# First queries and keys projected once for four head pairs, one PSUM pool, and merged narrow scores in an attention and quantised linear kernel

**Profile.** The page is one execution under the profiler, slowest core; times in us unless marked ns, Lnnn a source line. Parts: engine busy times, 40 slices in busy tenths (PEclk is TensorE's granted clock), DMA queues, the critical chain, the costliest instruction groups (busy, mean ns, idle before and its releaser), DMA issues.

```text
span 330.9 us, 5622 instructions; the slowest of 8 cores (326.2 to 330.9 us)
## 1 busy us (share of the span) xinstructions
PE 315.9 (95%) x1982; PEld 190.5 (58%) x1982; DVE 247.1 (75%) x491; ACT 188.6 (57%) x384; POOL 95.1 (29%) x126
## 2 busy tenths in 40 slices
PE   6899999999999999999999999999999899999693
PEld 2367766556656455666555566665555566666462
DVE  6605589999887887798678878876888859646764
ACT  1442332664667776585787668666856458557213
POOL 9830322434242001425100142400003334214332
PEclk9999999999999999999999999999999899999689
DMA  6993265827709100020870000000000000000001
GB/s 93 303 236 99 111 110 118 126 81 105 117 8 129 17 4 0 2 48 4 135 200 2 0 2 1 3 2 2 0 0 3 2 2 0 2 35 32 3 0 63
DMA packets 12700, 18.19 MB, mean 55 GB/s; under 512 B 1792, under 2 KB 6400, under 8 KB 12672
## 3 DMA queue, kind: packets, MB, share of 16 engines
q1 hardware_dynamic: 12672, 17.83, 26.1%
HBM read 8.65 MB, written 3.15 MB: 36 GB/s over the span
## 4 chain that ended last, share of the span: by engine, by line
PE 78%; DVE 13%; POOL 3%; DMA 2%; issue 1%; ACT 1%; SPq 0%; POOLq 0%; DVEq 0%
PE psum L1016 20%; PE psum L1046 20%; PE psum L1067 18%; PE psum L955 6%; PE psum L968 4%; DVE tops L1359 3%; DVE psum L1354 2%; DMA xqT<-in_xq_t 2%; PE psum L981 2%; POOL probs L1495 2%; PE psum L1114 2%; PE psum L1077 1%; PE psum L1144 1%; PE psum L1103 1%; PE psum L1120 1%
## 5 line engine op out<-in xcount | busy, mean ns | idle before, releaser
L1224 ACT ACTIVATE probs<-psum 128x512 f32<-128x512 f32 (+4 forms) x302 | 151.4, 558 | 65.7 <-PE psum L1046 62.5
L1359 DVE TENSOR_REDUCE tops<-psum 128x2 f32<-128x1024 f32 (+1 forms) x104 | 120.8, 1200 | 37.8 <-PE psum L1016 27.1
L1046 PE MATMUL psum<-q_st,k_st 128*128 128x512 f32 (+7 forms) x432 | 109.9, 346 | 0.0
L1016 PE MATMUL psum<-k_st,q_st 126*128 126x512 f32 (+1 forms) x320 | 101.0, 400 | 1.4 <-DVE tops L1359 0.7
L1046 PEld LDWEIGHTS psum<-q_st,k_st 128*128 128x128 f32 x432 | 70.7, 191 | 44.5 <-ACT probs L1224 24.8
L1495 POOL TENSOR_TENSOR probs<-probs,cut 128x256 uint32<-128x256 uint32 x64 | 48.3, 765 | 112.5 <-ACT probs L1224 110.0
L1067 PE MATMUL psum<-probs,v_st 128*17 128x512 f32 (+7 forms) x864 | 74.8, 439 | 2.4 <-POOL probs L1495 2.2
L1354 DVE CUSTOM_DVE_ANT_0 psum<-psum,edge 128x256 f32<-128x256 f32 (+1 forms) x112 | 59.2, 586 | 13.8 <-PE psum L1016 13.7
L1016 PEld LDWEIGHTS psum<-k_st,q_st 126*128 126x128 f32 x320 | 54.2, 189 | 26.2 <-DVE tops L1359 11.8
L1067 PEld LDWEIGHTS psum<-probs,v_st 128*17 128x17 f32 x864 | 17.0, 96 | 28.8 <-ACT probs L1224 12.6
L1474 POOL TENSOR_TENSOR parts_k<-w_fT,parts_k 128x512 fp32r<-128x512 f32 x8 | 10.2, 1277 | 30.9 <-ACT w_fT L1172 30.9
(11 more groups left out here) (86 smaller groups left out, 219.9 us busy)
## 6 DMA issues: line engine op xcount, KB each, us to landing
k_st<-parts_k SPq DMA_DIRECT2D x21, 256.0 KB, 5.8
q_st<-q_parts SPq DMA_DIRECT2D x42, 64.0 KB, 2.6
xT<-in_x_t SPq DMA_DIRECT2D x4, 512.0 KB, 9.1
q_parts<-parts_q SPq DMA_DIRECT2D x4, 512.0 KB, 4.5
xqT<-in_xq_t SPq DMA_DIRECT2D x2, 512.0 KB, 10.2
x_res<-in_x_own SPq DMA_DIRECT2D x1, 1024.0 KB, 9.2
out<-x_res SPq DMA_DIRECT2D x3, 256.0 KB, 2.2
k_st<-parts_k SPq DMA_DIRECT2D x6, 64.0 KB, 2.1
```

Source lines behind the costliest of these rows:

```text
L1016: last = nc.tensor.matmul(part_of(item, half, keys), q_st[:TOP_ROW, n % QBUFS, p, half, at:at + P], k[:TOP_ROW, pair, kc * CH:kc * CH + ke ...
L1046: last = nc.tensor.matmul(slot(use)[:, 0, at * cols:(at + 1) * cols], k[:, pair, kb * P:(kb + 1) * P], q_st[:, n % QBUFS, p, half, columns ...
L1224: nc.scalar.activation(probs[:, s % PROBS, h + 1 - n:h + 1, columns(s)], slot(use)[:, 0, :n * cols].rearrange("p (h q) -> p h q", h=n), AC ...
L1359: nc.vector.tensor_reduce(top, both_of(item, keys), AX_X, ALU.max).then_inc(freed(item)[0], 1)
```

**Timings so far.**

- median of 3 runs: 332.0 us
- profiled execution: 332.72 us
- its span, slowest core: 330.9 us (cores 326.2 to 330.9)
- TensorE matmul busy: 315.9 us (95%), 1982 instructions
- weight load busy: 190.5 us (58%)
- DVE busy: 247.1 us (75%), 491 instructions
- ACT busy: 188.6 us (57%), 384 instructions
- GpSimd busy: 95.1 us (29%)
- chain that ended last: TensorE 78%, DVE 13%, GpSimd 3%, DMA 2%

**Reference program.**

```python
# x: (4, 2048, 256); 16 heads of 16 (D = 256)
Q, K, V = (split_heads(x @ w, 16) for w in (qw, kw, vw))
score = einsum('bhqd,bhkd->bhqk', Q, K) / sqrt(256)
score = score - 1e10 * (1 - causal)
attn = merge_heads(einsum('bhqk,bhkd->bhqd', softmax(score), V)) @ ow
x = layernorm(x + attn)
# both operands in blocks of 32: scale = max|.| / 7.5, values to the FP6 (E2M3) grid
out = dequantised(x) @ dequantised(weight).T + bias
x = layernorm(x + out)
```

**Modification.** The first 512 queries and the first 512 keys are each projected once for all four head pairs of the first weight block: each pair is one column tile of 32 partitions, so a "lift" is sixteen matmuls instead of the twelve for one pair. ACT then copies a pair's 32 rows to the two partition groups that hold high parts (four copies of a query pair, two of a key pair), and DVE writes the low part in the third ("raise"). The first key block's and first query block's ordinary projections, their GpSimd and DMA steps, and the load of chunk 1's queries are dropped. The three groups of PSUM banks become one pool of seven, from which the planner takes a bank for every item. The scores of a step with 256 columns a head or fewer take both heads of a pair in one matmul. Chunks 1, 2 and 5 join chunk 0 in adding the causal edge by a matmul ("MASKED"), where DVE had added it while reducing. The planner's constants and the order of the items beside the last chunk are new.

```diff
--- before.py
+++ after.py
@@ -128,7 +128,6 @@
 CUTS = [s for s in range(NSTEP) if on_diagonal(s)]
 LAG = 3
 PROBS = LAG + 1
-BANKS = 3
 
 
 def pieces(n):
...
-STACK_TIME, STACK_HALF, STAGE_TIME, QUERIES_TIME, LANDING = 6300, 4000, 1450, 3000, 2000
-LIFT_LEAD, K_LEAD, Q_LEAD = 11289, 23774, 30458
+STACK_TIME, STAGE_TIME, QUERIES_TIME, LANDING = 6300, 1450, 3000, 2000
+LIFT_LEAD, K_LEAD, Q_LEAD = 8217, 23639, 25490
 SHARED = ("shift", "sums", "turn_pair", "proj", "v")
 LAST_ITEMS = [
...
-LAST_AT = (0, -1, 0, 1, 1, 1, 2, 3, 3, 3, 4, 6, 8, 10, 11, 12, 15, 16, 14, 19, 19, 19, 19, 20, 21, 21, 22)
+LAST_AT = (0, -6, 0, 0, 1, 1, 2, 2, 2, 2, 7, 5, 3, 9, 9, 11, 14, 15, 15, 16, 18, 17, 19, 19, 21, 22, 22)
 WAKE_FIRST, WAKE_LINEAR = 4, 3
 DEPTH = 6
-EARLIER, LATER = {"waiting": 414, "urgent": 304, "piece": 166, "score": 18, "pv": 25}, 87
-WAKE_TIME, WAKE_MARGIN, LATER_FRONT, SPACING = 215, 100, -114, 5345
-MASKED = (0,)
-BEHIND, LEAD = 3929, 1474
-PIECE_BANKS = (4, 5, 6, 7)
-MORE_BANK = 6
+EARLIER, LATER = {"waiting": 423, "urgent": 248, "piece": 166, "score": 29, "pv": 25}, 2500
+WAKE_TIME, WAKE_MARGIN, LATER_FRONT, SPACING = 215, 100, 1120, 3576
+MASKED = (0, 1, 2, 5)
+BEHIND, LEAD = 380, 5099
+HEADS_BANK = 3
+BANKS = tuple(bank for bank in range(8) if bank != HEADS_BANK)
+TURN_BANK, SUM_BANKS = 4, (5, 7)
+TURN_BANKS = (TURN_BANK, 6)
...
-    lift = lambda t, b, *pairs: [("lift", t, b, d) for d in pairs]
     keys = lambda oc, i: [("proj", "k", oc, i, b) for b in range(2)]
     asked = lambda oc, i: [("proj", "q", oc, i, 0)]
     v = lambda i: [("v", i, b) for b in range(2)]
-    jobs = [*lift("k", 0, 1), *keys(0, 0)[1:], *asked(0, 0), *keys(0, 0)[:1], *v(0), *v(1), *keys(0, 1), *asked(0, 1), *v(2), *v(3),
+    raises = [("raise", t, 0, d) for d in range(OCP) for t in "qk"]
+    jobs = [*keys(0, 0)[LIFTED:], *v(0), *v(1), *keys(0, 1), *asked(0, 1), *v(2), *v(3),
             *asked(1, 0), *keys(1, 0), *asked(1, 1), *keys(1, 1)]
+    lifted_at = {}
...
+    def do_raise():
+        item = raises.pop(0)
+        _, t, b, d = item
+        at = lifted_at[t, b]
+        for _ in range(4 if t == "q" else 2):
+            at = act_on(at, CH)
+        for _ in range(2 if t == "q" else 1):
+            at = on("dve", at, 1.08 * CH + 137)
+        done[item] = at
+        flat.append(item)
+        if not any(other[1:3] == (t, b) for other in raises):
+            banks[home["lift", t, b][0]] = (at, next(turns))
...
     clock["pe"] = LOADED["q"][0]
-    first = [*lift("q", 0, 0, 1), *lift("k", 0, 0)]
-    jobs[:0] = first
-    for k in range(len(first)):
-        fill(job_ready(0) + BACK)
-        do_job(0)
+    do_lift("q", 0)
+    do_lift("k", 0)
+    for _ in range(2 * PAIRS):
+        do_raise()
     flat.append(("edge",))
     while s_next < NSTEP or pv_next < NSTEP:
         now = clock["pe"]
+        while raises and due(raises[0]) <= now:
+            do_raise()
         options = []
...
+ON_BANKS = ("lift", "proj", "v", "shift", "weights", "piece", "sums", "half_out", "turn_pair", "turn_heads", "turn_deq")
+MAKERS = ("front", "other")
+LAST_SUMS = ("sums", len(SECTIONS) - 1)
...
+READERS = ("exp", "raised", "front_act", "act", "dve")
+RAISES = [item for item in ORDER if item[0] == "raise"]
+READ, AFTER, MADE, reads = {}, {}, {}, dict.fromkeys(READERS, 0)
+used, made_by, late_banks = dict.fromkeys(BANKS), {"front": 0, "other": 0}, itertools.cycle(TURN_BANKS)
+for item in ORDER:
+    use = ("scores", item[1], item[2] // together(item[1])) if item[0] == "scores" else item
+    if item[0] == "attn_x" and item[1] < PAIR:
+        AFTER[item] = [used[SUM_BANKS[item[1]]]]
+    if use in AFTER or item[0] not in (*ON_BANKS, "scores"):
+        continue
+    if use not in HOME:
+        early = use[0] == "weights" or use[0] in ("turn_heads", "turn_deq") and use[1] < EARLY
+        HOME[use] = [TURN_BANK if early else next(late_banks)]
+    own, who = HOME[use], reader(use)
+    halves = 2 if by_half(use) else 1
+    AFTER[use] = [used[bank] for bank in own]
+    if who == "exp":
+        READ[use] = [(who, BANK_USE[use] + 1)]
+    elif who == "raised":
+        READ[use] = [(who, max(k for k, item in enumerate(RAISES) if item[1:3] == use[1:]) + 1)]
     else:
+        READ[use] = [(who, reads[who] + half + 1) for half in range(halves)]
+        reads[who] += halves
+    if who != "exp":
+        maker = "front" if who in ("raised", "front_act") else "other"
+        made_by[maker] += halves if len(own) > 1 else 1
+        MADE[use] = maker, made_by[maker]
+    for half, bank in enumerate(own):
+        used[bank] = READ[use][half if len(own) > 1 and halves > 1 else -1]
...
-            bank = psum[:, PIECE_BANKS[1 + u % 2 * 2] if u < EARLY else u - EARLY]
+            bank = psum[:, SUM_BANKS[u % 2] if u < EARLY else u - EARLY]
...
         def queries_ready(n, p):
 
-            return (queries_in[n], 2 * TERMS * LANDED) if n else lifted("q", 0, p)
+            return raised("q", 0, n * PAIRS + p) if n < PAIRS else (queries_in[n], 2 * TERMS * LANDED)
 
         def keys_ready(g, p, kc):
 
             oc, d = divmod(g * PAIRS + p, OCP)
-            return lifted("k", kc, d) if g == 0 and kc < LIFTED else (stacked[oc][kc], copies(oc, kc) * LANDED)
+            return raised("k", kc, d) if oc == 0 and kc < LIFTED else (stacked[oc][kc], TERMS * LANDED)
 
...
-                    if oc == 0 and kc < LIFTED:
-                        for d in range(PAIRS, OCP):
-                            load(k_st[oc][rows, d, keys].bitcast(F32), parts[t][d:P:OCP, part].bitcast(F32), stacked[oc][kc])
-                    else:
-                        load(k_st[oc][rows, :, keys].bitcast(F32), parts[t][:, part].bitcast(F32), stacked[oc][kc])
+                    load(k_st[oc][rows, :, keys].bitcast(F32), parts[t][:, part].bitcast(F32), stacked[oc][kc])
...
-            def lift(t, b, d):
-
-                item = ("lift", t, b, d)
+            def lift(t, b):
+
+                item = ("lift", t, b)
                 once(q_in[0] if t == "q" else k_in[b], LANDED if b else 2 * LANDED)
                 wait_free(pe, item)
                 x = xqT if t == "q" else xT
                 for ic in range(IC):
-                    for term in range(TERMS):
-                        row = term * TERM_ROWS
+                    for d in range(OCP):
+                        row = d * TERM_ROWS
                         last = nc.tensor.matmul(slot(item)[row:row + TERM_ROWS, 0], w[t][:, ic, d:P:OCP],
                                                 x[:, ic, b * CH:(b + 1) * CH], start=ic == 0, stop=ic == IC - 1,
                                                 tile_position=(0, row))
@@ -1042,11 +1022,14 @@
 
                     wait_free(pe, use)
...
-                cols = width_of(s)
-                last = nc.tensor.matmul(slot(use)[:, 0, at * cols:(at + 1) * cols], k[:, pair, kb * P:(kb + 1) * P],
-                                        q_st[:, n % QBUFS, p, half, columns(s)], start=True, stop=True)
-                if at == together(s) - 1:
-                    last.then_inc(made(use)[0], 1)
+                cols, both = width_of(s), min(together(s), 2)
+                if half % both == 0:
+
+                    queries = q_st[:, n % QBUFS, p, half:half + both, columns(s)]
+                    dst = slot(use)[:, 0, at * cols:(at + both) * cols].rearrange("p (a n) -> p a n", a=both)
+                    last = nc.tensor.matmul(dst, k[:, pair, kb * P:(kb + 1) * P], queries, start=True, stop=True)
+                    if at + both == together(s):
+                        last.then_inc(made(use)[0], 1)
...
+                if u < PAIR:
+                    wait_free(pe, ("attn_x", u))
...
-            def lift(t, b, d):
-
-                item = ("lift", t, b, d)
+            def raise_(t, b, d):
+
+                item = ("lift", t, b)
                 act.wait_ge(*made(item))
-                if t == "k":
-                    nc.scalar.activation(k_first[:ONES_ROW, d, b * CH:(b + 1) * CH], slot(item)[:ONES_ROW, 0],
-                                         ACT.Copy).then_inc(lift_high, 1)
-                else:
+                src = slot(item)[d * TERM_ROWS:(d + 1) * TERM_ROWS, 0]
+                if t == "q":
                     act.wait_ge(halves_set, 1)
                     act.wait_ge(filled, 1)
-                    for half in range(2):
-                        nc.scalar.activation(q_st[:ONES_ROW, d // PAIRS, d % PAIRS, half], slot(item)[:ONES_ROW, 0],
-                                             ACT.Copy, scale=halves[:ONES_ROW, half:half + 1]).then_inc(lift_high, 1)
+                for half in range(2 if t == "q" else 1):
+                    for term, part in enumerate(K_TERMS if t == "k" else Q_TERMS):
+                        if part:
+                            continue
+                        rows = slice(term * TERM_ROWS, (term + 1) * TERM_ROWS)
+                        if t == "k":
```

(146 more changed lines are left out.)

42 lines of the change are left out of this document (13 added, 29 removed).

**Effect.** The kernel now needs 0.54% less time.

The kernel takes 331.0 us, against 332.7 us before (medians of 20 runs each); the ratio is 0.9946, 95% interval 0.9922 to 0.9969. It is 1.8 us faster, where 5.2 us were forecast. The profiled execution took 332.39 us and its slowest core spans 330.6 us. That core alone (330.9 us before) hides what happened, so the cores are told apart here.

The account below looks back on a forecast made before the run. The prediction took TensorE to bound the kernel nearly everywhere; savings of 3.3, 3.5 and 4.4 us against 5.8 and 0.7 us added gave -4.7 us, and half a microsecond more for the last stage gave 326.8 us, range 321.8 to 331.6.

Parts of the forecast that it names:

- the 4.7 us of the forecast's sum: Whole kernel: -3.3 - 3.5 - 4.4 + 5.8 + 0.7 = -4.7 us, before half a microsecond for the reordered last stage.
- 0.7 us of waiting: Front: ACT's twelve copies end near 19 us, values projections cover that; 0.7 us was allowed for waiting for keys.
- The lifts and projections: Start: shared projections of pairs save 3.3 us; one key and one query projection vanish, 3.5 us.
- The front behind the first piece: Front: work taken from TensorE comes off the end if the front still feeds it; values projections cover ACT's copies, 0.7 us waiting.
- The strongest way to the other side: Front: doubled copies and subtractions delay first reductions and scores beyond TensorE's savings, edge matmuls on top; 333.5 us, slower chance 0.08.
- The merged scores: Narrow score steps: merging saves 0.22, 0.20 and 0.07 us per step of width 64, 128 and 192; 4.4 us in nine sections.
- The edge matmuls: Three more chunks add the edge by matmul: 48 matmuls, each moving the next start by 0.12 us, adding 5.8 us.
- The last stage: End of the kernel: the reordered last stage saves half a microsecond more.

**Why the forecast had the side right and the size wrong.**

**The main cause of the 1.8 us.** It is a kept clock, which the forecast did not speak of; most of what made the side right was therefore luck. Before, TensorE ran short of work where the last chunk starts (busy 2.33 of 4 us on all eight cores), and on five of them was then granted 1.2 GHz from 260 us on, for 3.4 us, and on six again near 308 us. A stretch at half clock cost 1.2 us at the first place (203.6 us on core 0, which fell, against 202.4 on core 6, which did not, from the first values to those of the last chunk) and 1.9 us at the second (21.1 against 19.2 us from the last values to the end). After, TensorE is busy 3.85 of those 4 us and no core falls there. Over the 33 executions before and 18 after that can be compared, 38% of the cores before had a mean clock under 0.991, after 1%; the mean span of a core fell by 1.4 us (328.65 to 327.23), that of the slowest by 1.8 us (330.84 to 329.08), but that of the cores with a clock of at least 0.998 by 0.3 us only (327.3 to 327.0). With the scores put back to one matmul for each head the clock stayed just as high, and with the merge alone put into the kernel before it did not, where the gap was even wider (busy 1.95 of 4 us): the merge does not keep it. Nor do the edge matmuls, as without them TensorE is as busy there as after. That leaves the new order of the items and the common pool of banks, and which of the two does it was not separated. This explains the first place only. Ahead of the second, TensorE is short of work after as before (busy 2.27 and 2.08 of 4 us), and why only two cores fell there instead of six is not shown. The Trainium skill, TensorE: Matmul & The Clock Gate, Part 1, says that "the default state is throttled, and activity releases the throttle"; the trace agrees in part: full clock where TensorE had work and, on core 0, 0.57 on average right behind the 4 us with 1.67 us of gaps, but core 6 had the same gaps and kept 1.00.

**Why the 4.7 us of the forecast's sum did not come.** It was the waits. The forecast took every microsecond off or onto TensorE at face value, because it was busy for 49.91 of 50 us and 19.73 of 20, and added 0.7 us of waiting. The work was sized right: without idle matmuls it fell from 302.1 to 296.5 us over the whole trace of core 6, by 5.6 us, where its terms add up to 5.4. But TensorE's idle time and idle matmuls grew from 22.6 to 27.9 us, by 5.3. DVE's reductions stood close behind it, and idle matmuls laid into waits had counted as busy time.

- *The lifts and projections, -6.8 us.* The work did go: lifts from 7.2 to 3.8 us, projections from 17.7 to 15.3 (2.4 us, not 3.5). It reached the first piece, which comes 3.5 us earlier on core 6 (25.3 to 21.8 us) and 3.0 to 3.5 on most. But the start now hangs on the arrival of `xT`, 21.1 to 26.6 us in one execution, and on the slowest core nothing was left of it (26.56 and 26.61 us). The 0.7 us allowed for waiting for keys were 2.14 us there, and half clock behind them.
- *The front behind the first piece.* This is the step that failed: the forecast let the saved work come off the end provided the front still fed TensorE, took it that the value projections would cover ACT's copies, and allowed 0.7 us of waiting in all. But projections had been taken away or put off, and DVE's work had not. In the 30 us behind the first piece TensorE did 27.5 us of useful work before and 23.7 after; projections and value projections fell from 13.3 to 6.2 us of it while DVE's busy time rose from 22.5 to 25.6 us. The stretch from the first piece to the first values grew from 37.5 to 44.2 us, part of it work for later chunks that the new order puts there; DVE was busy 29.9 us of it before and 35.9 after. Without the idle matmuls it still took 44.1, with 3.2 us of visible waits for DVE's maxima; with half of the columns of the reductions in the first two chunks left out as well, it took 40.9 and the waits were 0.3 us. So about 3 us, what the early start gave, were handed to DVE.
- *The strongest way to the other side.* The forecast's strongest argument for a slower kernel named the doubled copies and subtractions as what would hold the front. Shortening the subtractions of two pairs by 2.1 us gave 0.3 us: the right engine, the wrong instructions. The copies were not tried by themselves; one wait of 1.4 us for ACT stands in the front.
- *The merged scores, -4.4 us.* TensorE saved 4.1 us with the merge alone, well sized, but 1.9 us came off in the old order and 2.4 in the new. In the last chunk of the old order TensorE did 1.1 us less and waited 1.0 us more. What holds the narrow steps there is shown in part only: over the whole trace TensorE's visible waits for ACT's exponential went from none to 0.6 us and those for GpSimd's cut from 2.2 to 2.6. Four 64-wide scores had taken 0.47 us to the next start, and 0.27 us as two of 128 columns; the forecast called these 256-column passes and put them at 0.24. The Trainium skill, TensorE: Matmul & The Clock Gate, section on LDWEIGHTS, puts a weight load at P / 1.2 ns for P columns, an estimate of 107 ns for 128 columns; the trace agrees roughly, with 0.11 to 0.12 us from one narrow score to the next at 64, 128 and 192 columns alike.
- *The edge matmuls, +5.8 us.* With the edge back on DVE in the three chunks a core got only 1.6 us shorter. Up to the first values the matmuls were free, and even 0.7 us better than DVE's slower form; behind them they cost 2.3 us.
- *The last stage, -0.5 us.* From the first values of the last chunk to its last the time went from 41.7 to 38.7 us; the merge had no part in it (38.8 us with the scores unmerged). Some of the 3 us are scores done ahead of its start (21504 score columns are left from there on instead of 23040), so the sum of all stages is what counts: 300.8 to 304.0 us behind the first piece, for a start 3.5 us earlier.

Added up for core 6, at full clock in both kernels: 3.5 us earlier, 0.3 us less work behind the first piece, 3.4 us more waiting and idle matmuls there; 0.4 us are left. The other 1.4 us of the 1.8 are put down to the clock, by difference.

**What to carry to other kernels.**

A busy share of 99% says that an engine has something to run, not that less work ends sooner: take out idle matmuls, look how near the next engine is in the same stretch, and don't count a saving there as whole until a run with the part alone shows it (of the 4.1 us of the merged scores 1.9 to 2.4 arrived). With several cores, cut each trace at a point where a common dependence starts and compare stages on cores with full clock; then look at which wait sets the start on the slowest core, and at short gaps late in the kernel, since on five of eight cores 1.67 us of gaps within 4 us cost another 1.2 us behind them.

**What was not expected of the hardware.**

- The granted clock fell on some cores and not on others behind the same gap: in the kernel before, core 6 was busy 1.38 of 3 us from 257 us on and kept full clock, core 0 was busy 1.33 and lost it. So the profile of one core can't tell whether a gap costs.
- Sixteen matmuls in four column tiles took 1.95 us, twelve in three 1.83 (half of 24 in 3.66): here a fourth tile cost 0.12 us.
- ACT took 0.70 us for a scaled copy of 32 partitions by 512 columns (four in 2.79), not less than for 96 partitions (two in 1.26, 0.63 each): fewer partitions bought nothing.
